# Seven half products per group, spread over seven slots instead of four; Gram and attention products share one PSUM bank

### What is the reference?

```python
def ffn(x, w_fc, w_proj):
    h = bitlinear(x, w_fc)             # LayerNorm, 8-bit rounding, weights in {-1, 0, 1} * mean|w|
    h = gelu(h, approximate=False)
    return bitlinear(h, w_proj)

def attn(x, W, b):
    q, k, v = split(x @ W + b, 3)
    qn = q / norm(q, axis=1)           # axis 1 is the sequence
    kn = k / norm(k, axis=1)
    return qn * sum(kn * v, axis=1)

# x: (2, 2048, 512); w_fc: (2048, 512); w_proj: (512, 2048); W: (512, 1536)
x = x + 0.5 * ffn(layernorm(x), w_fc, w_proj)
x = x + attn(layernorm(x), W, b)
x = x + 0.5 * ffn(layernorm(x), w_fc, w_proj)
```

### What does the change do?

A group of seven half products now lies over seven slots, and the last three of them overlap the first slots of the next group: product 7 of a group is issued at the start of the next one's first slot, product 3 in its second, product 4 in its third. A bank HY is added (for product 5, then the copy of product 1 and product 2), beside HG; the second bank for Gram and attention products, S1, is given up for it. The GELU of a block runs three slots after its slot (`DELAY`), its projection six slots after (`LAG`), in tile 0 as well. The order of the blocks within a group, and the slots of the row work and stores, move to suit. The additions that make the weight blocks T1 to T4 move from GpSimd to VectorE. The core of the diff:

```diff
-    LAG = 4
+    LAG = 6
+    DELAY = 3
...
         H = [bank("H0"), bank("H1")]
-        HG = bank("HG")
+        HY, HG = bank("HY"), bank("HG")
         A = [bank("A0"), bank("A1")]
-        S = [bank("S0"), bank("S1")]
-        SQ = bank("SQ")
+        S0, SQ = bank("S0"), bank("SQ")
 
         def A_of(u):
 
-            return S[u - 2] if u in (2, 3) else A[u % 2]
-        X0 = [S[0], S[1], HG, SQ]
+            return (S0, SQ)[u - 2] if u in (2, 3) else A[u % 2]
+        X0 = [S0, SQ, HG, HY]
...
-        Q_AT = (2, 4, 6, 8)
+        Q_AT = (2, 5, 8, 11)
...
-            return 2 * (g // 2) + e // 2, 2 * (g % 2) + (0, 1, 1, 0)[e]
+            return 2 * (g // 2) + e % 2, 2 * (g % 2) + (0, 1, 1, 0)[e]
...
-            def make_blocks(q):
-                tt, w = nc.gpsimd.tensor_tensor, wf[:, q]
-                tt(w[:, T3], w[:, B22], w[:, B12], ALU.subtract, saturate=False).then_inc(blocks_made, 1)
-                pool.wait_ge(blocks_made, 4 * q + 1)
-                tt(w[:, T2], w[:, T3], w[:, B11], ALU.add, saturate=False).then_inc(blocks_made, 1)
-                pool.wait_ge(blocks_made, 4 * q + 2)
-                tt(w[:, T4], w[:, B21], w[:, T2], ALU.subtract, saturate=False).then_inc(blocks_made, 1)
-            def make_T1(q):
-                pool.wait_ge(h_ready, 8 * (q + 1))
-                nc.gpsimd.tensor_tensor(wf[:, q, T1], wf[:, q, B12], wf[:, q, B11], ALU.subtract,
-                                        saturate=False).then_inc(blocks_made, 1)
...
-            def fc(n, s):
-                G, t = SUB * (n - 1) + s // 4, s % 4
-                M, N = H[G % 2], H[(G + 1) % 2]
-                if t == 0:
+            def fc(slot):
+                G, t = slot // 4, slot % 4
+                if t == 0 and G > 0:
+                    pe.wait_ge(c12_seeded, G)
+                    product(G - 1, H[(G - 1) % 2], S3, T3, False, p7_done)
+                if t == 0 and G < GROUPS:
                     if G < 2:
                         pe.wait_ge(blocks_made, 4 * (G + 1))
+                        pe.wait_ge(gelu_done, STEPS - 1 + G)
+                    else:
+                        pe.wait_ge(gelu_done, STEPS + 4 * (G - 1))
                     if G % 2 == 0:
                         for i in range(3):
                             pe.wait_ge(xT_landed[i], 16 * (G // 2 + 1))
-                    pe.wait_ge(gelu_done, STEPS - 1 if G == 0 else STEPS + 4 * (G - 1) + 1)
-                    product(G, M, A11, B11, True, p1_done)
-                    if G == 0:
+                    product(G, H[G % 2], A11, B11, True, p1_done)
+                    if G > 0:
+                        pe.wait_ge(gelu_done, STEPS + 4 * (G - 1) + 1)
+                    product(G, HY, S1, T1, True, p5_done)
+                if t == (1 if G < GROUPS else 0) and G > 0:
+                    if G == 1:
                         pe.wait_ge(tsum_saved, 1)
-                    else:
-                        pe.wait_ge(gelu_done, STEPS + 4 * (G - 1) + 2)
-                    product(G, HG, S1, T1, True, p5_done)
-                if t == 1:
+                    product(G - 1, HG, S4, B22, False, p3_done)
+                if t == (2 if G < GROUPS else 1) and G > 0:
+                    pe.wait_ge(c22_made, G)
+                    product(G - 1, H[(G - 1) % 2], A22, T4, False, p4_done)
+                if t == 2 and G < GROUPS:
                     pe.wait_ge(p1_copied, G + 1)
-                    product(G, M, S2, T2, False, p6_done)
-                    product(G, N, A12, B21, False, p2_done)
-                if t == 2:
-                    pe.wait_ge(c12_seeded, G + 1)
-                    product(G, M, S3, T3, False, p7_done)
-                    product(G, HG, S4, B22, False, p3_done)
-                if t == 3:
-                    pe.wait_ge(c22_made, G + 1)
-                    product(G, M, A22, T4, False, p4_done)
+                    product(G, H[G % 2], S2, T2, False, p6_done)
+                if t == 3 and G < GROUPS:
+                    product(G, HY, A12, B21, False, p2_done)
 
...
-                first, last_q = (j == 0, j == 3) if n == 0 else (s % 8 in (0, 2), s % 8 in (5, 7))
+                first, last_q = (j == 0, j == 3) if n == 0 else (s % 8 in (0, 1), s % 8 in (6, 7))
                 if first and n > 0:
                     pe.wait_ge(x_sub, u - 3 if u < 6 else u - 1)
...
-                if m < 2 and with_q:
-                    pe.wait_ge(q_mul, SUB * (n - (NT - 1)) + 3 + m)
-                wait(pe, gram_saved, DC * (n - 1) + m - 1)
+                if m == 0 and with_q:
+                    pe.wait_ge(q_mul, SUB * (n - (NT - 1)) + SUB)
+                wait(pe, gram_saved, DC * (n - 1) + m)
                 w = D - m * P + (m > 0)
-                g = S[m % 2]
+                g = S0
...
-                if s < 2:
+                if s == 0:
                     pe.wait_ge(gram_saved, DC * min(n - 1, NT))
-                    wait(pe, q_mul, SUB * m)
                     pe.wait_ge(s_saved, 2 if m < TPB else 4)
-                if s >= 2:
-                    pe.wait_ge(q_mul, SUB * m + s - 1)
+                wait(pe, q_mul, SUB * m + s)
                 for c in range(DC):
                     for i, (l, r) in enumerate(((0, 0), (0, 1), (1, 0))):
-                        last = nc.tensor.matmul(S[s % 2][:], qT[:, DC * l + c, s * P:(s + 1) * P], U[:, 0, r, c, :],
+                        last = nc.tensor.matmul(S0[:], qT[:, DC * l + c, s * P:(s + 1) * P], U[:, 0, r, c, :],
                                                 start=(c == 0 and i == 0), stop=(c == DC - 1 and i == 2))
...
                     if n == 0:
                         fc0(s)
+                        if s >= LAG:
+                            proj(0, s - LAG)
                     else:
-                        fc(n, s)
-                    if n == 0:
-                        for k in range(max(0, 4 * (s - 6) // 3), max(0, 4 * (s - 5) // 3) if s < 15 else 12):
-                            proj(0, k)
-                    elif s >= LAG:
-                        proj(n, s - LAG)
-                    else:
-                        proj(n - 1, STEPS - LAG + s)
+                        fc(STEPS * (n - 1) + s)
+                        proj(*divmod(STEPS * n + s - LAG, STEPS))
...
                 if drain:
-                    for s in range(STEPS - LAG, STEPS):
-                        proj(n, s)
+                    for s in range(LAG):
+                        if s < 2:
+                            fc(4 * GROUPS + s)
+                        proj(n, STEPS - LAG + s)
 
...
             def copy_p1(G):
                 act.wait_ge(p1_done, G + 1)
-                nc.scalar.activation(H[(G + 1) % 2][:], H[G % 2][:], ACT.Copy).then_inc(p1_copied, 1)
+                act.wait_ge(p5_saved, G + 1)
+                nc.scalar.activation(HY[:], H[G % 2][:], ACT.Copy).then_inc(p1_copied, 1)
 
             def save_p5(G):
                 act.wait_ge(p5_done, G + 1)
                 wait(act, c22_made, G)
-                nc.scalar.activation(E5[:], HG[:], ACT.Copy).then_inc(p5_saved, 1)
+                nc.scalar.activation(E5[:], HY[:], ACT.Copy).then_inc(p5_saved, 1)
 
             def gelu(n, s):
                 i, j = sub_quarter(n, s)
@@ -797,8 +782,8 @@
                 if n == 0:
                     act.wait_ge(h_ready, Q + 1)
                 else:
-                    src = (H[(G + 1) % 2][:], HG[:], gf[:, Q % G_RING, :], H[G % 2][:])[e]
-                    act.wait_ge((p2_done, p3_done, c22_made, p4_done)[e], G + 1)
+                    src = (HY[:], gf[:, Q % G_RING, :], HG[:], H[G % 2][:])[e]
+                    act.wait_ge((p2_done, c22_made, p3_done, p4_done)[e], G + 1)
...
+            def hidden(Q, G=None):
+                if Q >= STEPS:
+                    gelu(*divmod(Q, STEPS))
+                    high(*divmod(Q, STEPS))
+                if G is not None:
+                    save_p5(G)
+                    copy_p1(G)
+                if Q >= STEPS:
+                    square(*divmod(Q, STEPS))
             def tile(n, with_gram, with_q, nxt, hooks=None):
                 for s in range(STEPS):
-                    G, t = SUB * (n - 1) + s // 4, s % 4
-                    if t == 0:
-                        copy_p1(G)
-                        save_p5(G)
-                        if G > 0:
-                            p, at = (n, s) if s > 0 else (n - 1, STEPS)
-                            for q in (3, 2, 1):
-                                square(p, at - q)
-                    if t == 1:
-                        gelu(n, s - 1)
-                        high(n, s - 1)
-                        square(n, s - 1)
-                    if t == 2:
-                        for q in (s - 1, s):
-                            gelu(n, q)
-                            high(n, q)
-                    if t == 3:
-                        gelu(n, s)
-                        high(n, s)
```

(165 more changed lines are left out.)

### What did one profiled run look like?

The page is one execution under the profiler, slowest core; times in us unless marked ns, Lnnn a source line. Parts: engine busy times, 40 slices in busy tenths (PEclk is TensorE's granted clock), DMA queues, the critical chain, the costliest instruction groups (busy, mean ns, idle before and its releaser), DMA issues.

```text
span 1108.0 us, 16566 instructions
## 1 busy us (share of the span) xinstructions
PE 1039.7 (94%) x5204; PEld 485.9 (44%) x5204; DVE 838.2 (76%) x1954; ACT 755.1 (68%) x1634; POOL 220.6 (20%) x272
## 2 busy tenths in 40 slices
PE   3978898998999899998999999999899999999998
PEld 1433343443444344453454444445444444444443
DVE  7997868788786758787877867766878687775755
ACT  6745657687786655677667685575677868675875
POOL 0362322112221402301210223111101111111200
PEclk9999999999999899999999999999999999999999
DMA  9626676677764755647555746864757667585665
GB/s 341 134 56 117 133 140 128 119 142 136 139 110 84 138 120 116 128 91 119 93 104 91 139 91 126 172 132 96 129 110 147 120 129 147 105 147 111 129 129 114
DMA packets 436999, 139.78 MB, mean 126 GB/s; under 512 B 425904, under 2 KB 425904, under 8 KB 436400
## 3 DMA queue, kind: packets, MB, share of 16 engines
q1 hardware_dynamic: 430848, 123.00, 57.8%
q0 software_dynamic: 4512, 15.73, 5.2%
q10 hardware_dynamic: 1552, 0.01, 0.1%
HBM read 25.17 MB, written 8.39 MB: 30 GB/s over the span
## 4 chain that ended last, share of the span: by engine, by line
PE 64%; DVE 17%; issue 10%; ACT 3%; POOL 3%; DMA 3%; SPq 1%; DVEq 0%; ACTq 0%; POOLq 0%
PE A L564 25%; PE H L518 17%; PE HG L518 7%; PE S L602 5%; PE S L581 5%; DVE scratch L1060 2%; PE SQ L677 2%; DVE scratch L1041 2%; DMA X<-x 1%; DVE X L1110 1%; DVE wp L1379 1%; DVE scratch L1013 1%; DVE SB L1377 1%; POOL pw L376 1%; DVE stA L959 1%
## 5 line engine op out<-in xcount | busy, mean ns | idle before, releaser
L564 PE MATMUL A<-wp,scratch 128*128 128x512 fp8e4 x1984 | 469.3, 380 | 5.8 <-DVE wp L1379 2.3
L518 PE MATMUL H<-wf,xT 128*128 128x512 fp8e4 x1200 | 302.9, 384 | 29.6 <-DVE HG L1048 24.7
L564 PEld LDWEIGHTS A<-wp,scratch 128*128 128x128 f16 x1984 | 194.0, 98 | 243.6 <-issue 6.9
L1060 DVE SCALAR_TENSOR_TENSOR scratch<-scratch,kap 128x512 f16<-128x512 f32 x256 | 193.6, 758 | 98.7 <-ACT scratch L812 98.0
L812 ACT ACTIVATE scratch<-scratch,kap 128x512 f16<-128x512 f32 x256 | 184.8, 722 | 8.4
L518 PEld LDWEIGHTS H<-wf,xT 128*128 128x128 f16 x1200 | 115.5, 98 | 169.7 <-DVE HG L1048 32.2
L804 ACT ACTIVATE scratch<-H,hscale 128x512 f32<-128x512 f32 x136 | 92.5, 680 | 130.2 <-PE H L518 115.6
L819 ACT ACTIVATE scratch<-scratch 128x512 fp8e4<-128x512 f32 x256 | 159.4, 622 | 3.8
L518 PE MATMUL HG<-wf,xT 128*128 128x512 fp8e4 x480 | 125.8, 385 | 0.0
L376 POOL TENSOR_TENSOR pw<-ve,half 128x2 f32<-128x2 f32 (+1 forms) x31 | 30.6, 986 | 457.2 <-DVE ve L982 457.2
L804 ACT ACTIVATE scratch<-HG,hscale 128x512 f32<-128x512 f32 x60 | 41.1, 685 | 99.0 <-PE HG L518 99.0
(11 more groups left out here) (204 smaller groups left out, 1182.1 us busy)
## 6 DMA issues: line engine op xcount, KB each, us to landing
out<-X SPq DMA_DIRECT2D x32, 256.0 KB, 2.8
X<-x POOLq DMA_DIRECT2D x14, 512.0 KB, 4.6
X<-wfT SPq DMA_DIRECT2D x4, 1024.0 KB, 10.1
scratch<-scratch SPq DMA_TRANSPOSE x256, 3.2
qT<-WT POOLq DMA_DIRECT2D x12, 256.0 KB, 3.5
Gacc<-WT POOLq DMA_DIRECT2D x12, 256.0 KB, 3.4
X<-wpT SPq DMA_DIRECT2D x2, 1024.0 KB, 16.1
scratch<-wpT SPq DMA_DIRECT2D x2, 1024.0 KB, 16.3
```

What stands on the lines that cost most here:

```text
L518: last = nc.tensor.matmul(dst[:], xT_block(G // 2, rows, h, c), wf[:, G % 2, block, c, :], start=start and c == 0 and h == 0, stop=False, ...
L564: last = nc.tensor.matmul(A_of(u)[:], GT[:, Q % T_RING, 4 * h + f, :], wp[:, 4 * j + f, :], start=(first and f == 0 and h == 0), stop=(las ...
L1060: V.scalar_tensor_tensor(g[:, D:2 * D], gf[:, Q % G_RING, :], kap[:, 0:1], g[:, 0:D], ALU.mult, ALU.subtract).then_inc(lo_done, 1)
```

### What were the times without the change?

| | |
|---|---|
| Timed runs, us | 1110.43, 1112.62, 1114.37 (median 1112.62) |
| The profiled execution's own time, us | 1109.85 |
| Its span, us | 1108.0 |
| TensorE matmul busy | 1039.7 us, 94% (5204 matmuls) |
| VectorE busy | 838.2 us, 76% |
| ScalarE busy | 755.1 us, 68% |
| GpSimd busy | 220.6 us, 20% |
| Mean granted TensorE clock | 0.991 |

### What happened to the run time?

About level: a run takes 0.47% less time than it did.

| | before | after |
|---|---|---|
| Median of the timed runs, us | 1111.03 (8 runs) | 1105.47 (8 runs) |
| Range of the runs, us | 1109.47 to 1114.37 | 1103.44 to 1108.59 |
| Span of the profiled execution, us | 1108.0 | 1103.6 |
| Mean granted TensorE clock | 0.991 | 0.992 |
| GpSimd busy, us | 220.6 | 203.8 |

The ratio after to before is 0.9953, 95% interval 0.9937 to 0.9970: 5.6 us faster, where 20 us were forecast.

What follows compares the result with a forecast made beforehand. TensorE was taken to bound the kernel, so only idle time and lost clock could come back. The terms 22 + 4 - 4 - 2 gave 20 us saved: 1092 us predicted, range 1078 to 1108 us.

Steps and rivals of the forecast that it cites:

- what the moved additions cost: Tile 0: six weight-block additions moved to VectorE, some 1.4 us each, 8 us of work, 4 us reaching the end.
- what the longer schedule gives back: Seven-product groups over seven slots: some 4.8 us to hide C12's seed addition, about 22 of 24.7 us of waits back.
- one bank for Gram and attention: Gram and attention products: sharing a single bank should cost about 2 us.
- the forecast's way to come out slower: Eight tiles: Gram products wait for VectorE to empty the one bank, 29 us, giving about 1121 us; chance of slower 0.10.
- The clock: TensorE windows with gaps: granted clock 0.95 to 0.97, 1.00 without stops; fewer gaps give back about 4 us more.

### Why the forecast had the sign right and the size and source wrong

**The main cause.** The kernel is faster since eight 8-bit additions on weight blocks left GpSimd. In tile 0 they ran beside VectorE's wide instructions and made them slow: 3.03 and 3.98 us rather than 1.28 and 2.35. Moved alone into the old kernel they took it from 1110.64 to 1102.16 us, 8.5 us. Put back on GpSimd in the new kernel, they left it at 1112.13 us against 1110.64, a ratio of 1.0010 whose interval (0.9994 to 1.0026) allows a gain of 0.06% at most. And five such additions on GpSimd on data that nothing reads took the 1102 us kernel back to 1110.02 us, with five VectorE instructions longer by 8.0 us together. That last run shows that the cost does not need a late result of GpSimd.

The Trainium skill, "SBUF — State Buffer", section "SBUF: two separate sides", says that VectorE and GpSimd share a pair of ports under an exclusive lock, taken by VectorE in a two-port mode or with two inputs in SBUF. The traces agree as far as they show it: two statistics instructions with one input kept their 1.28 us beside GpSimd's addition, the split with two inputs went from 0.73 to 1.84 us, and one with two inputs of two elements per partition went from 0.16 to 1.89 us and ended at 62.20 us, with GpSimd's addition ending at 62.18 us. The 2048-wide comparison has one input in SBUF and went from 1.28 to 3.03 us; which mode it runs in no trace shows, but it goes through 2048 elements in the time in which the statistics take 1024.

**The step that failed first: what the moved additions cost.** The forecast counted them as 8 us more work on a full VectorE, 4 us of it in the total. The work was sized well: the six in tile 0 took 1.22 us each, 7.3 us. The sign was wrong: 8.5 us gained where 4 us lost were entered, 12.5 us apart. The forecast priced what VectorE takes on and put at nothing what it loses while GpSimd adds: seven VectorE instructions in tile 0 were 11.4 us longer together beside the additions, more than the 9.8 us that all eight additions take on VectorE. With the additions alone moved, four of them (4.9 us) stand ahead of the last transpose that TensorE's first half product needs, and this transpose is issued at 76.94 us rather than 84.85. The trace before already showed the loss: two instructions of the same line and size at 2.35 us (from 45.23 us) and 3.98 us (from 54.19 us), with GpSimd busy beside the slow one. So the sign of the whole came out right by luck: the gain came from the term that was entered as a loss, and the schedule, which was to bring it, measured 1112.13 us against 1110.64 without the moved additions.

**The step that failed most: what the longer schedule gives back.** Some 22 of 24.7 us of seed waits were to go; 8.4 us went. The forecast counted the slack on TensorE, 4.8 us, and took VectorE to be there in time. VectorE runs in program order, and its seed addition stood behind row work and behind a split that waits for ScalarE. Moving the seed ahead of that split took the wait from 16.3 to 9.2 us, but the total fell by just 2.3 us by the medians (1105.5 to 1103.1, not clear of noise), and waits for transposes rose by 1.7 us. The largest of the remaining ones, 5.67 us in tile 1, is where four of the moved block additions, 4.9 us, stand in front of the first seed; with them on GpSimd it was 0.25 us.

**The term that was too small: one bank for Gram and attention.** It was sized at 2 us. TensorE waited 10.2 us for the copies out of that bank. With two banks in six of the eight Gram tiles the wait fell to 2.6 us and the kernel took 1100.14 us, 5.3 us less by the medians; this is the largest single loss of the new schedule that a run showed. The chance of this path was seen: the forecast's way to come out slower was this wait, with 29 us over eight tiles. It came in six places, at up to 3.0 us each, and did not outweigh the rest.

**A term that was left out.** The first Gram product of a tile waits 3.7 us more in two tiles, with one bank or two. In the changed kernel VectorE's last split of the attention rows was moved from slot 10 to slot 11, and the trace has it end at 261.03 us and the product start at 261.13 us. That this is its cause was read from the times and not tried. Waits of the projection for transposed blocks grew from 1.3 to 5.8 us.

**The clock.** Some 4 us were to come back from a better granted clock. The mean went from 0.991 to 0.992, nothing to speak of, and TensorE still paused. The reading behind this term was too simple: windows of the kernel before with gaps had 0.95 to 0.97 in some cases, but the one from 496 to 562 us, with 5.0 us idle, had 1.00. In the changed kernel the pause of 5.67 us at tile 1's seed is followed by eight half-product matmuls that take 3.25 us and not 1.90, in a window whose granted clock is 0.94. That pause cost more than its length.

In sum, 20 us were forecast. Measured were 8.5 us for the moved additions and about -3 us for all else (1102.2 to 1105.5 us, two comparisons whose intervals overlap a little), 5.6 us in all.

### What carries over to other kernels?

When a change moves work between VectorE and GpSimd, first compare instructions of the same line and shape in the trace: where they take 1.28 us at one place and 3.02 at another with GpSimd busy beside them, moving GpSimd's work onto the full VectorE can make the kernel faster. Slowed instructions do not show as idle time in the profile: they are longer. Slack that a schedule gives on the engine that waits is worth only what the engine waited for can use in its own order: write out both orders. A bank given up to make a pipeline longer has to be charged with the copies that now stand between its products.

### What did the runs show of the hardware?

- An 8-bit addition of 1024 elements per partition took 1.22 us on VectorE and 2.02 to 2.87 us on GpSimd in tile 0. The Trainium skill, "GPSIMD Engine Reference", section "Engine selection", advises VectorE for elementwise work on a tile and puts GpSimd at about twice the time with two inputs; these rows agree, and add that VectorE lost up to 1.75 us per instruction beside it.
- The loss has the size of the overlap: with GpSimd busy to 52.59 us, the instruction that began at 50.66 us ended at 53.68 us, 1.09 us later, and alone it takes 1.28 us. An instruction on two elements per partition, 0.16 us alone, took 1.89 us and ended with the addition beside it (62.20 and 62.18 us). GpSimd's times in a profile are rough.
